# A graph-attention kernel without its mask product, with rebuilt output jobs and the last job on VectorE and TensorE

### What is the reference?

```python
def gat_layer(x, graph, W, b):
    h = x @ W
    s = jnp.einsum('bnd,bmd->bnm', h, h) * graph
    s = jnp.where(s == 0.0, NEG_INF, s)          # NEG_INF = -1e16
    a = jax.nn.softmax(s, axis=2)
    return jnp.einsum('bnm,bmd->bnd', a, h) + b
...
heads = jax.vmap(lambda W, b: gat_layer(flow_x, graph, W, b))(Wh, bh)
cat = jnp.moveaxis(heads, 0, 2).reshape(B, N, H * D)
x = jax.nn.leaky_relu(cat, negative_slope=0.01)
out = gat_layer(x, graph, W_out, b_out)
return jax.nn.leaky_relu(out, negative_slope=0.01)
...
x = _layernorm(x + _L0_gnn_ref(x, adj, adj, L0_gnn_weight, L0_gnn_bias), axis=-1)
x = _layernorm(x + _L1_gnn_ref(x, adj, L1_gnn_Wh, L1_gnn_bh, L1_gnn_W_out, L1_gnn_b_out), axis=-1)
```

### What does the change do?

It has four parts. (1) The mask product goes (with the mask and the DVE work that made it); every tile, not only the even ones, gets the huge factor, and ScalarE takes Abs and then Exp(-x) on all of them. (2) The output jobs are rebuilt: leaky ReLU and residual come from two VectorE operations that read PSUM, the small steps of the layer norm (mean, variance, scaling) move from VectorE to ScalarE and one to GpSimd and are spread over several tiles, the two sums are added by a reduction, the row buffer is three deep, and the stores and the loads of `h` stand later in the DMA queue's list. (3) The last job's eight shifts are made by VectorE instead of GpSimd. (4) The last job's sums come spread over all partitions out of the ones product, and VectorE inverts and multiplies straight from PSUM, with no pass through DRAM. The core of the diff:

```diff
 
 NEG_INF = -1e16
 LOWEST = -3e38
-NEAR_ONE = 1 + 2.0 ** -20 + 2.0 ** -23
-LARGE = 2.0 ** 100 * NEAR_ONE
-FAR = -(2.0 ** 100)
...
+LAG_SUB_LAST = 10
+SQUARED_AT = {1: (0, 1, 2, 3), 2: (4, 5), 3: (6, 7)}
+SCALED_AT = {0: (0, 1), 2: (2, 3), 4: (4, 5), 5: (6, 7)}
 
 
...
@@ -756,13 +766,13 @@
                     store_max(j - 1)
                 if t == 1 and 1 <= j <= JOBS:
                     spread_max(j - 1)
-                if t == 2 and 0 <= j - 3 < JOBS:
+                if t == 2 and 0 <= j - 3 < JOBS - 1:
                     store_recip(j - 3)
-                if t == 3 and 0 <= j - 3 < JOBS:
+                if t == 3 and 0 <= j - 3 < JOBS - 1:
                     spread_recip(j - 3)
-                if t == 6 and is_out(j - 2):
+                if t == 6 and is_out(j - 2) and j - 2 < JOBS - 1:
                     store_sums_two(j - 2 - HEADS)
-                if t == 7 and is_out(j - 2):
+                if t == 7 and is_out(j - 2) and j - 2 < JOBS - 1:
                     load_sums_two(j - 2 - HEADS)
                 if t == 6 and is_head(j - 2):
...
@@ -776,19 +786,20 @@
                     else:
                         sp.wait_ge(s_acc, H)
                     sp.dma_start(h_dram[b], h_acc[:]).then_inc(s_hst, 16)
-                if t == 1 and is_out(j + 1):
+                if t == 4 and is_out(j + 1):
                     load_h(j + 1 - HEADS)
                 if t == 4 and is_out(j - 3):
                     i = j - 3 - HEADS
 
-                    wait(sp, s_fr, i)
+                    wait(sp, s_fu, i)
                     sp.dma_start(x1_b[:].rearrange("p t c -> p (t c)"), x1_dram[i]).then_inc(s_x1, 16)
-                if t == 2 and is_out(j - 5):
-                    i = j - 5 - HEADS
+                if t == 5 and is_out(j - 6):
+                    i = j - 6 - HEADS
 
                     sp.wait_ge(s_fz, NT * (i + 1))
-                    sp.dma_start(out[i].rearrange("(t p) c -> p t c", p=P), last_s[:, i % 2]).then_inc(s_store, 16)
-            sp.wait_ge(s_store, 16 * B)
+                    sp.dma_start(out[i].rearrange("(t p) c -> p t c", p=P), last_s[:, i % 3]).then_inc(s_store[i % 3], 16)
+            for k in range(3):
+                sp.wait_ge(s_store[k], 16 * ((B + 2 - k) // 3))
 
         @block.tensor
...
@@ -826,14 +837,7 @@
                 wait(pe, s_b, g - 1)
                 for a in range(2):
                     last = nc.tensor.matmul(scores[:, g % 2, half(a)], y[part(a), j % 2, t * P:(t + 1) * P],
-                                            x_turned[part(a), n % 2], start=True, stop=(t % 2 == 0))
-                if t % 2 == 1:
-                    pe.wait_ge(s_far, 1)
-                    pe.wait_ge(s_mask, 1)
-                    for a in range(2):
-                        for k in range(2):
-                            last = nc.tensor.matmul(scores[part(k), g % 2, half(a)], far[:, part(k)],
-                                                    mask[:, t // 2, half(a)], start=False, stop=True)
+                                            x_turned[part(a), n % 2], start=True, stop=True)
                 last.then_inc(s_sc, 1)
 
...
@@ -860,6 +864,10 @@
                     for k in range(2):
                         for a in range(2):
                             row = 32 * (2 * k + a)
+                            if j == JOBS - 1:
+                                last = nc.tensor.matmul(extra[part(a)], ones[:, 0:C], place(g + k)[:, half(a)],
+                                                        start=(t + k == 0), stop=(t + k == NT - 1))
+                                continue
                             last = nc.tensor.matmul(extra[row:row + 32], ones[:, 0:32], place(g + k)[:, half(a)],
                                                     start=(t == 0), stop=(t == NT - 2))
...
                 for k in range(NT // 2):
                     last = nc.tensor.transpose(small[:, 0, k * P:(k + 1) * P], h_bias[:, k * P:(k + 1) * P], ident[:])
                 last.then_inc(s_ht, 1)
 
             def out_rows(i):
 
-                pe.wait_ge(s_norm, HEADS + i + 1)
+                if i < B - 1:
+                    pe.wait_ge(s_norm, HEADS + i + 1)
+                else:
+                    pe.wait_ge(s_ln, 1)
                 pe.wait_ge(s_hr, min(i + 4, B))
                 pe.wait_ge(s_acc, H)
-                wait(pe, s_fm, i)
+                wait(pe, s_fr, i)
                 for k in range(NT // 2):
-                    last = nc.tensor.transpose(small[:, 0, k * P:(k + 1) * P], mixed_n[:, k * P:(k + 1) * P], ident[:])
+                    last = nc.tensor.transpose(small[:, 0].rearrange("p (a k c) -> p k a c", a=2, c=C)[:, k],
+                                               mixed_n[:, k * P:(k + 1) * P], ident[:])
                 last.then_inc(s_row, 1)
 
...
@@ -961,16 +973,12 @@
 
             def abs_tile(g):
 
-                act.wait_ge(s_sub, g + 1)
+                wait_shifted(act, g)
                 nc.scalar.activation(place(g), place(g), ACT.Abs).then_inc(s_abs, 1)
 
             def exp_tile(g):
-                if g % 2 == 1:
-                    act.wait_ge(s_sub, g + 1)
-                    nc.scalar.activation(place(g), place(g), ACT.Exp).then_inc(s_exp, 1)
-                else:
-                    act.wait_ge(s_abs, g // 2 + 1)
-                    nc.scalar.activation(place(g), place(g), ACT.Exp, scale=-1.0).then_inc(s_exp, 1)
+                act.wait_ge(s_abs, g + 1)
+                nc.scalar.activation(place(g), place(g), ACT.Exp, scale=-1.0).then_inc(s_exp, 1)
 
             def copy_mixed(q):
...
@@ -989,21 +997,36 @@
                 wait(act, s_ht, i)
                 nc.scalar.activation(h_bias[:], x_turned[:, (B + i) % 2], ACT.Identity, bias=out_bias[:]).then_inc(s_hb, 1)
 
-            def out_sloped(i):
-
-                act.wait_ge(s_row, i + 1)
-                act.wait_ge(s_out1, HEADS)
-                wait(act, s_fq, NT * i)
-                nc.scalar.activation(fin[:].rearrange("p (a k) c -> p a k c", a=2),
-                                     small[:, 0].rearrange("p (k a c) -> p a k c", a=2, c=C), ACT.Copy,
-                                     scale=SLOPE).then_inc(s_fs, 1)
-
-            def out_squares(i):
-
-                act.wait_ge(s_fn, i + 1)
-                for t in range(NT):
-                    nc.scalar.activation(fin[:, t], last_s[:, i % 2, t], ACT.Square, bias=stat[:, i % 2, 1, t:t + 1],
+            def out_positive(i):
+                if i == 0:
+                    act.wait_ge(s_eps, 1)
+
+                act.wait_ge(s_fu, i + 1)
+                nc.scalar.activation(small[:, 0], small[:, 0], ACT.Relu, scale=1.0 - SLOPE).then_inc(s_fs, 1)
+
+            def out_squares(i, parts):
+
+                if parts[0] == 0:
+                    act.wait_ge(s_ft, i + 1)
+                    nc.scalar.activation(stat[:, i % 2, 1], stat[:, i % 2, 0], ACT.Copy, scale=-1.0 / C).then_inc(s_fn, 1)
+                    act.wait_ge(s_fn, i + 1)
+                    wait(act, s_fq, NT * i)
+                for t in parts:
+                    nc.scalar.activation(fin[:, t], last_s[:, i % 3, t], ACT.Square, bias=stat[:, i % 2, 1, t:t + 1],
                                          accum_out=stat[:, i % 2, 2, t:t + 1]).then_inc(s_fq, 1)
+                if parts[-1] < NT - 1:
+                    return
+                act.wait_ge(s_fq, NT * (i + 1))
+                nc.scalar.activation(stat[:, i % 2, 3], stat[:, i % 2, 2], ACT.Identity, scale=1.0 / C,
+                                     bias=eps[:]).then_inc(s_fv, 1)
+
+            def out_scaled(i, parts):
+
+                act.wait_ge(s_fb, i + 1)
+                for t in parts:
+                    nc.scalar.activation(last_s[:, i % 3, t], last_s[:, i % 3, t], ACT.Identity,
+                                         scale=stat[:, i % 2, 3, t:t + 1], bias=stat[:, i % 2, 1, t:t + 1]
+                                         ).then_inc(s_fz, 1)
 
             def copy_max(j):
...
@@ -1030,14 +1053,14 @@
             y_copy(0)
             for g in range(END):
                 j, t = g // NT, g % NT
-                if 0 <= j - 2 < JOBS and t == 6:
+                if 0 <= g - LAG_ABS < TILES:
+                    abs_tile(g - LAG_ABS)
+                if 0 <= g - LAG_EXP < TILES:
+                    exp_tile(g - LAG_EXP)
+                if 0 <= j - 2 < JOBS - 1 and t == 6:
                     copy_mixed(j - 2)
                     if is_out(j - 2):
                         copy_sums(j - 2 - HEADS)
-                if 0 <= g - LAG_ABS < TILES and (g - LAG_ABS) % 2 == 0:
-                    abs_tile(g - LAG_ABS)
-                if 0 <= g - LAG_EXP < TILES:
-                    exp_tile(g - LAG_EXP)
                 if 1 <= j <= JOBS and t == 0:
                     copy_max(j - 1)
                 if is_head(j - 4) and j % H == 3 and t == 1 and j - 4 < HEADS - H:
...
                 if is_out(j - 3) and t == 7:
-                    out_sloped(j - 3 - HEADS)
```

(155 more changed lines are left out.)

### Where does the old version spend its time?

The page is one execution under the profiler, slowest core; times in us unless marked ns, Lnnn a source line. Parts: engine busy times, 40 slices in busy tenths (PEclk is TensorE's granted clock), DMA queues, the critical chain, the costliest instruction groups (busy, mean ns, idle before and its releaser), DMA issues.

```text
span 1743.9 us, 22564 instructions
## 1 busy us (share of the span) xinstructions
PE 1619.6 (93%) x7658; PEld 587.2 (34%) x7658; DVE 1574.6 (90%) x2134; ACT 1099.9 (63%) x1351; POOL 1505.1 (86%) x719
## 2 busy tenths in 40 slices
PE   6996799999999999999999999999999999998873
PEld 5884233333333333333333333333333333222210
DVE  4756999999999999999999999999999999889875
ACT  4101477677767777776777776767677766665564
POOL 2522699999999999999999999999999999887874
PEclk8998999999999999999999999999999999999986
DMA  6023011111111111111111111111111112223211
GB/s 173 1 69 88 25 44 38 38 49 52 42 38 44 43 46 42 49 44 37 38 50 38 50 38 55 38 38 44 44 39 48 44 43 68 68 73 80 62 50 49
DMA packets 87367, 88.13 MB, mean 51 GB/s; under 512 B 58610, under 2 KB 61234, under 8 KB 87252
## 3 DMA queue, kind: packets, MB, share of 16 engines
q1 hardware_dynamic: 85204, 84.94, 16.3%
q0 software_dynamic: 320, 1.05, 0.2%
q10 hardware_dynamic: 1728, 0.69, 0.2%
HBM read 79.44 MB, written 7.21 MB: 50 GB/s over the span
## 4 chain that ended last, share of the span: by engine, by line
PE 25%; DVE 18%; POOL 18%; issue 15%; DMA 11%; ACT 3%; SPq 1%; POOLq 0%; DVEq 0%
POOL ring L1076 15%; DVE junk L1193 12%; PE scores L828 10%; PE mixed L855 8%; DMA recip_b<-recip_scratch 3%; DMA recip_scratch<-recip 3%; DMA max_b<-max_scratch 3%; POOL mixed_n L1084 3%; PE scores L835 3%; DVE ring L1197 2%; PE small L813 2%; ACT ring L970 2%; DVE acted L1119 1%; PE extra L890 1%; DMA max_scratch<-max_rows 1%
## 5 line engine op out<-in xcount | busy, mean ns | idle before, releaser
L1076 POOL TENSOR_TENSOR ring<-ring,max_b 128x1024 f32<-128x1024 f32 x576 | 1349.7, 2380 | 51.3 <-DMA max_b<-max_scratch 50.1
L1193 DVE CUSTOM_DVE_ANT_0 junk<-scores,graph 128x1024 bf16<-128x1024 f32 x576 | 701.0, 1217 | 47.9 <-PE scores L828 44.9
L1197 DVE SCALAR_TENSOR_TENSOR ring<-scores,graph_turned 128x1024 f32<-128x1024 f32 x576 | 702.7, 1220 | 0.0
L828 PE MATMUL scores<-x_turned,y 64*128 64x512 f32 x2304 | 624.5, 627 | 27.8 <-DVE ring L1197 26.5
L855 PE MATMUL mixed<-ring,x_rows 128*64 128x512 f32 x2304 | 551.4, 598 | 13.6 <-ACT ring L970 13.4
L965 ACT ACTIVATE ring<-ring 128x1024 f32<-128x1024 f32 x288 | 304.1, 1056 | 212.2 <-POOL ring L1076 211.0
L828 PEld LDWEIGHTS scores<-x_turned,y 64*128 64x128 f32 x2304 | 183.8, 185 | 421.6 <-issue 216.7
L973 ACT ACTIVATE ring<-ring 128x1024 f32<-128x1024 f32 x288 | 300.8, 1044 | 0.0
L970 ACT ACTIVATE ring<-ring 128x1024 f32<-128x1024 f32 x288 | 300.1, 1042 | 0.0
L855 PEld LDWEIGHTS mixed<-ring,x_rows 128*64 128x64 f32 x2304 | 161.1, 138 | 244.0 <-issue 154.5
L835 PE MATMUL scores<-mask,far 128*64 128x512 fp8e4 x1152 | 180.8, 394 | 0.0
(11 more groups left out here) (129 smaller groups left out, 843.6 us busy)
## 6 DMA issues: line engine op xcount, KB each, us to landing
max_b<-max_scratch SPq DMA_DIRECT2D x72, 512.0 KB, 3.6
recip_b<-recip_scratch SPq DMA_DIRECT2D x144, 128.0 KB, 2.9
graph<-in_adj SPq DMA_DIRECT2D x16, 512.0 KB, 4.4
y<-h_scratch SPq DMA_DIRECT2D x32, 128.0 KB, 4.4
x_scratch<-rows SPq DMA_DIRECT2D x8, 256.0 KB, 2.8
x_rows<-x_scratch SPq DMA_DIRECT2D x16, 128.0 KB, 2.4
sum_scratch<-mixed_s SPq DMA_DIRECT2D x128, 2.0 KB
h_scratch<-h_acc SPq DMA_DIRECT2D x8, 256.0 KB, 3.0
```

Source lines behind the costliest of these rows:

```text
L828: last = nc.tensor.matmul(scores[:, g % 2, half(a)], y[part(a), j % 2, t * P:(t + 1) * P], x_turned[part(a), n % 2], start=True, stop=(t % ...
L1076: nc.gpsimd.tensor_tensor(place(g), place(g), max_b[:, j % 2], ALU.subtract).then_inc(s_sub, 1)
L1193: nc.vector.tensor_tensor_reduce(out=junk[:], in0=scores[:, g % 2], in1=graph[:, t], scale=1.0, scalar=LOWEST, op0=ALU.mult, op1=ALU.max, ...
L1197: nc.vector.scalar_tensor_tensor(out=place(g), in0=scores[:, g % 2], scalar=TINY, in1=turned[:, t], op0=ALU.add, op1=ALU.mult).then_inc(s_ ...
```

### How fast was the old version?

| | |
|---|---|
| time, median of 3 | 1758.87 us (1758.13 to 1760.98) |
| profiled execution | 1745.71 us, span 1743.9 us |
| TensorE busy | 1619.6 us (93%) |
| VectorE busy | 1574.6 us (90%) |
| GpSimd busy | 1505.1 us (86%) |
| ScalarE busy | 1099.9 us (63%) |
| GpSimd busy from 400 to 700 us | 294.31 of 300 us |
| ScalarE busy from 400 to 700 us | 215.92 of 300 us |
| shares of the chain of waits | TensorE 25%, VectorE 18%, GpSimd 18%, issue 15%, DMA 11%, ScalarE 3% |

### Did it help?

Run time went down by 0.65%.

The kernel after takes 1746.03 us (median of 4, 1745.82 to 1748.49) against 1758.5 us (1755.37 to 1760.98): ratio 0.9935, 95% interval 0.9912 to 0.9958. That is 12 us off where 42 were forecast: inside the stated range, but less than a third of the gain. The profiled execution took 1748.49 us, its span is 1746.7 us. The profiled execution of the kernel before (span 1743.9 us) was quicker than all of its other ones; a second profile of it has a span of 1753.6 us.

The account below looks back on a forecast made before the run. GpSimd was to bound the head jobs and ScalarE the rebuilt output jobs; 12 + 16 + 5 + 10 - 1 = 42 us off 1758.87 gave about 1717 us, range 1690 to 1762.

Parts of the forecast that it names:

- GpSimd idles only for DMAs that TensorE's and VectorE's progress releases: Head jobs: GpSimd was taken as the floor, its shifts and normalisation filling 20 of some 20.4 us a job.
- the added work fits into ScalarE's time: Head jobs: four more Abs, 4.2 us a job on 14.7 us busy, were to fit with little room.
- The mask product gives back 12 us in the head jobs: Head jobs: dropping 122 us of busy TensorE returns about half of GpSimd's roughly 25 us idle, 12 us.
- ScalarE keeps its waits and becomes the limit: Head jobs: ScalarE keeps about 3 us a job of TensorE waits, reaches 21.9 us; about 1825 us, chance of slower 0.12.
- The output jobs: Output jobs: VectorE's held-up small steps go, saving 3 us in each of five or six jobs, 16 us.
- ScalarE is then the limit: Output jobs: sixteen large activations and some 8 us of small ones make ScalarE the limit at 24 us a job.
- The last job: Last job: shifts on VectorE 5 us, sums without DRAM 10 us, final layer-norm steps costing 1 us.
- eight shifts on VectorE: Last job: they replace 19 us of GpSimd, counted as 5 us because ScalarE follows behind.
- the sums straight from PSUM: Last job: 13.2 us through DRAM replaced by two VectorE operations of 1 to 2 us each, saving 10 us.
- less 1: Last job: the final layer-norm steps on other engines give 1 us back.
- The inversion: Last job: one of two VectorE operations replacing the pass through DRAM, counted at 1 to 2 us.

### Why was the prediction wrong?

**The main cause: one moved line cost about three quarters of what the rest gained.** 42 us less were forecast, and 12 us came. The change also put ScalarE's copy of the mixed sums, of 0.58 us, behind the Abs and Exp of its step. With only this copy put back, the changed kernel takes 1712.4 us instead of 1746.0, 44 us less than the kernel before in the same set of runs. So the line costs 34 us in the kernel as changed (32 us by ratios), and the measured gain is what it left. The changed kernel came to GpSimd's normalisation of the last head job at 1556.2 us, with the copy put back at 1520.2 us; behind this mark the two took 190.5 and 189.9 us. The loss lies in the head jobs.

**The step that failed.** The forecast said that in the head jobs GpSimd idles only for DMAs that TensorE's and VectorE's progress releases. It had ScalarE's four added Abs in its sum, but gave the moved copy, which stands in its diff, no term. The runs show that the way to these DMAs also goes through ScalarE's list, and that here the order in this list cost more than its length: with all the added Abs and the copy at its old place a head job took 20.33 us on the mean of 48, against 20.44 and 20.54 us in two profiles of the kernel before, and with the copy moved 20.86 us. That the added work fits into ScalarE's time was right.

**How 0.58 us a job become 34 us.** ScalarE executes in order. Once in each head job GpSimd puts its normalisation of 1.29 us between two shifts, and in the job read here ScalarE stands 1.56 us in front of the next Abs. At its old place the copy ran before this gap, and three engines wait for what it releases or what stands behind it: TensorE cannot reuse the bank before it (66.8 us of waiting from 400 to 1400 us, none with the line put back), the scaled copy for VectorE follows it (62.4 us, then 41.1), and the row maxima, which ScalarE copies out after four more passes, have to be spread before GpSimd may begin the next job (38.4 us, then 11.1). VectorE's wait is not what holds GpSimd: with the scaled copy moved ahead as well it was gone, and the time of 1709.0 us is not clearly below 1712.4. GpSimd's own work fills 20.0 of a head job's 20.4 us, so its wait is what counts: from 400 to 1400 us it made 385 shifts with the line moved and 394 with it put back.

**"The mask product gives back 12 us in the head jobs" is neither shown nor refuted.** With the copy at its old place the kernels with and without the mask product take 1713.5 and 1712.4 us in two sets of runs, 3 us apart by ratios, no difference that these runs resolve. Below this sum there may be two effects: without the mask product the last head job was normalised at 1520.2 and not at 1531.6 us, 11 us earlier, and the rest took 189.9 and not 184.7 us, 5 us more, where ScalarE is nearly full. But two profiles of one kernel lay 7.5 us apart at that mark. With the copy behind, dropping the mask product makes it worse, 1746.0 against 1733.6 us. A reason would be that the four Abs of 1.05 us a job use up the slack in which ScalarE could catch up: with the mask product and the copy ahead it waited 107 us at the copy in 1000 us, without the mask product 6 us. That is argued, and no run isolates it. Neither "the place" nor "the load" alone explains the loss; the place costs 20 us at half the Abs and 34 us at all of them.

**"ScalarE keeps its waits and becomes the limit" was the nearest rival, at the wrong size and in the wrong form.** It was priced at 96 us, as if every wait of the old list stayed beside the new work. ScalarE did not become the busiest: from 400 to 1400 us it was busy 870 us and GpSimd 957, and it still waited 89 us for GpSimd. What grew is the way through it from a shift to the row maxima.

**The output jobs were right in cause and near in size.** VectorE's small steps were held up. The same 128x8 operation took 2.30 us at 1655.36 us, while GpSimd ran, and 0.17 us while it didn't (1.49 us in the median of its eight executions); here are GpSimd at the first (two shifts, of which the first took 2.34 us) and the second operation, both in the kernel before:

```profile
1655.29 4.65 POOL L1076 TENSOR_TENSOR ring<-ring,max_b 128x1024 f32<-128x1024 f32 x2 [1.23 <-DMA max_b<-max_scratch]
...
1721.82 0.17 DVE L1149 TENSOR_SCALAR fstat<-fstat 128x8 f32<-128x8 f32 x1
```

The Trainium skill, page "SBUF — State Buffer", section "SBUF: two separate sides", says that VectorE and GpSimd share a port pair as an exclusive lock: a GpSimd operation, and a VectorE operation in a two-port mode (or one with two SBUF inputs beside a GpSimd operation that reads SBUF), hold it for a whole instruction, with the other one blocked. The trace agrees in time, since the 2.30 us end at 1657.66 us and the shift at 1657.63; that this operation, with one SBUF input, ran in a two-port mode no trace shows. After the change none of these steps is left on VectorE; its operations there over 128x512 take 0.68 us, and its busy time in a middle output job fell from 25.3 to 27.3 of 29 us to 19.9 to 20.5 of 24. ScalarE is then the limit, as forecast, busy 23.6 of 24 us, and a middle output job takes 22.9 to 24.7 us instead of 27.5 to 29.3. Counted were 16 us. From the last head job's normalisation to the last Exp the time fell from 181.2 to 164.4 us, 17 us. With the mask product kept and the copy at its old place, the output jobs and the last job as changed bring 40 us in all: 27 to 29 us behind the last head job's normalisation and 6 to 8 us in the seven jobs ahead of it, for which the forecast had no term. Two things stay open: no run undoes single pieces of the rebuilding, so the later loads and stores and the third row buffer are not told from the moved steps, and TensorE's granted clock in the middle output jobs was 0.90 to 0.98 before and 1.00 after.

**The last job was worth a third of its forecast.** Counted were 5 us for eight shifts on VectorE and 10 us for the sums straight from PSUM, less 1. With the last job made like all others, its last Exp ends 164.5 us after the last head job's normalisation, against 164.4 us with the shifts on VectorE: nothing, since ScalarE had a full list and was behind either way. The sums bring 5 us. The inversion was counted at 1 to 2 us; over 512 columns it took 3.35 us, against 0.69 us for the product of the same size, and it began 3.3 us after TensorE had finished its last product, because VectorE's list has the residual and the row sums of job 70, the output job before, ahead of it. The Trainium skill, page "VectorE: DVE Perf Modes", section "First, the fixed hardware budget", says that the reciprocal is made by an iterative divide with a repeat count of 8. The trace has 6.5 ns a column against 1.35 for the product, slower by five and not by eight; that the repeats are the reason no run here shows. By whole times this part is worth 1.7 us (medians) to 7 us (ratios).

What stays open besides: two executions of the unchanged kernel before came to the last head job at 1532.0 and at 1539.6 us with nearly the same granted clock (0.978 and 0.979), and what decides it was not found.

### What carries over to other kernels?

Price every moved line of an in-order engine, not only the added and removed work: ask what it waits for at its new place, and who waits for what stands behind it. A short copy that empties a shared bank belongs ahead of work that waits for another engine. Measure the parts of a change at both settings of the others: this copy's place cost 20 us with Abs on every other tile and 34 us with Abs on all.

### What was not expected of the hardware?

A reciprocal on VectorE over 128x512 took 3.35 us, five times a product of that size, while one over 128x8 took 0.20 us, so moving an inversion from the turned form of 8 columns to the spread form of 512 costs 3 us on VectorE even where it saves two passes through DRAM. GpSimd's power of 128x8 took 1.64 us, while its product of 128x8 took 0.21 us. The subtraction of 128x1024 that takes GpSimd 2.38 us takes VectorE 1.22 us.
